# A float32 graph layer: 5 of 16 k pairs of its large product as two-by-two blocks in 7 products instead of 8

**Trace summary.** The page is one execution under the profiler, slowest core; times in us unless marked ns, Lnnn a source line. Parts: engine busy times, 40 slices in busy tenths (PEclk is TensorE's granted clock), DMA queues, the critical chain, the costliest instruction groups (busy, mean ns, idle before and its releaser), DMA issues.

```text
span 416.2 us, 5221 instructions
## 1 busy us (share of the span) xinstructions
PE 407.4 (98%) x1807; PEld 335.0 (80%) x1807; DVE 263.1 (63%) x419; ACT 203.0 (49%) x244; POOL 12.6 (3%) x19
## 2 busy tenths in 40 slices
PE   6999999999999999999999999999999999999994
PEld 4888888888888888888888888888888888888884
DVE  4899676368562866629664476636866377663265
ACT  5766654455444444445543565435634445443131
POOL 0070000000000000000000000000000000000000
PEclk9999999999999999999999999999999999999996
DMA  7998774248542484426744186433854249540000
GB/s 250 405 402 310 232 265 158 102 134 296 176 161 100 162 264 169 151 101 190 288 152 151 50 284 217 157 123 107 292 181 151 101 165 291 175 151 0 2 26 25
DMA packets 22315, 74.06 MB, mean 178 GB/s; under 512 B 2529, under 2 KB 2785, under 8 KB 22306
## 3 DMA queue, kind: packets, MB, share of 16 engines
q1 hardware_dynamic: 21746, 72.11, 49.7%
q0 software_dynamic: 560, 1.84, 1.3%
HBM read 71.83 MB, written 2.10 MB: 178 GB/s over the span
## 4 chain that ended last, share of the span: by engine, by line
PE 97%; DMA 1%; DVE 1%; SPq 0%; ACT 0%; issue 0%; DVEq 0%
PE acc L278 28%; PE acc L279 28%; PE acc L282 28%; PE mlp L298 3%; PE mlp L294 3%; PE mlp L295 3%; DMA x_in<-x 1%; PE merged L298 1%; PE merged L295 1%; PE merged L294 1%; PE turned L321 1%; DVE normed L612 0%; SPq L206 0%; DVE x_lo L529 0%; PE acc L310 0%; ACT x_hi L434 0%
## 5 line engine op out<-in xcount | busy, mean ns | idle before, releaser
L278 PE MATMUL acc<-a_hi,x_hi 128*128 128x512 f32 x512 | 200.6, 392 | 1.7 <-DVE x_lo L529 1.3
L279 PE MATMUL acc<-a_hi,x_lo 128*128 128x512 f32 x512 | 199.9, 390 | 0.0
L282 PE MATMUL acc<-a_lo,x_hi 128*128 128x512 f32 x512 | 199.4, 389 | 0.0
L543 DVE TENSOR_TENSOR a_lo<-a_in,a_hi 128x1024 fp32r<-128x1024 f32 x124 | 152.7, 1244 | 56.6 <-ACT a_hi L447 55.3
L447 ACT CAST a_hi<-a_in 128x1024 fp32r<-128x1024 f32 x124 | 127.8, 1047 | 32.9 <-DMA a_in<-adj_t 31.5
L278 PEld LDWEIGHTS acc<-a_hi,x_hi 128*128 128x128 f32 x512 | 96.1, 188 | 23.4 <-DVE x_lo L529 2.8
L282 PEld LDWEIGHTS acc<-a_lo,x_hi 128*128 128x128 f32 x512 | 96.1, 188 | 20.9 <-DVE a_lo L539 0.4
L279 PEld LDWEIGHTS acc<-a_hi,x_lo 128*128 128x128 f32 x512 | 96.1, 188 | 20.3
L463 ACT ACTIVATE h<-mlp,consts 128x512 f32<-128x512 f32 x45 | 30.9, 687 | 89.5 <-PE mlp L298 89.5
L548 DVE CAST h_hi<-h 128x512 fp32r<-128x512 f32 x60 | 25.6, 426 | 61.2 <-ACT h L463 54.2
L552 DVE TENSOR_TENSOR h_lo<-h,h_hi 128x512 fp32r<-128x512 f32 x60 | 41.5, 692 | 2.0
(11 more groups left out here) (106 smaller groups left out, 159.4 us busy)
## 6 DMA issues: line engine op xcount, KB each, us to landing
a_in<-adj_t SPq DMA_DIRECT2D x124, 512.0 KB, 4.0
x_sb<-x SPq DMA_DIRECT2D x8, 256.0 KB, 6.3
a_in<-adj_t SPq DMA_DIRECT2D x8, 256.0 KB, 5.7
x_in<-x SPq DMA_DIRECT2D x8, 256.0 KB, 6.2
out<-normed POOLq DMA_DIRECT2D x7, 256.0 KB, 5.0
consts<-wts SPq DMA_DIRECT2D x1, 516.5 KB, 6.5
out<-normed SPq DMA_DIRECT2D x2, 128.0 KB, 1.8
row_in<-bias_row SPq DMA_DIRECT2D x1, 2.5 KB
```

The lines of the kernel that those rows point to most:

```text
L278: nc.tensor.matmul(acc[b][:, :], xh, ah, start=(t == 0), stop=False)
L279: nc.tensor.matmul(acc[b][:, :], xl, ah, start=False, stop=False)
L282: last = nc.tensor.matmul(acc[b][:, :], xh, al, start=False, stop=(t == T - 1))
L543: nc.vector.tensor_tensor(a_lo[:, s, :], a_in[:, g % LOADS, :], a_hi[:, s, :].bitcast(F32), ALU.subtract).then_inc(a_lo_ready, 1)
```

**Timings so far.**

- Time, median of 3 runs: 416.77 us (416.59 to 416.88)
- The profiled execution's own time, span of its trace: 417.86 us, 416.2 us
- PE (TensorE matmul) busy: 407.4 us, 98%
- DVE (VectorE) busy: 263.1 us, 63%
- ACT (ScalarE) busy: 203.0 us, 49%
- POOL (GpSimd) busy: 12.6 us, 3%
- Share of PE in the chain of waits that ended last: 97%
- HBM read, written: 71.83 MB, 2.10 MB

**Computes.**

```python
def _cxin_conv(x, a, eps, W, b):          # once per branch, x1 and x2
    ax = a @ x                            # a: 4096x4096, x: 4096x128
    h = ax + (1.0 + eps[0]) * ax
    for i in range(3):
        h = jax.nn.relu(h @ W[i].T + b[i])
    return h
...
out1 = _cxin_conv(x1, adj, eps1, W1, b1)
out2 = _cxin_conv(x2, adj, eps2, W2, b2)
y = x1 + jnp.concatenate((out1, out2), axis=1) @ Wm.T + bm
return _layernorm(y, axis=-1)             # all float32; output 4096x128
```

**Change tried.** The chunks are taken in pairs. In 5 of the 16 k groups of a pair (a "quad") the four blocks of `adj` (two k tiles by two column halves, the two chunks) meet the four blocks of x (two k tiles by two branches) in 7 products with sums ahead and behind, where plain multiplication has 8. The other 11 groups ("units") of each chunk stay as they were, with both branches one after the other. ScalarE and VectorE split 7 blocks in a quad where they split 4; VectorE also makes four sums of blocks per quad, sums of x tiles in the first pair, and eight sums per pair behind the products. The sums of a pair take all eight PSUM banks, which layers and merges share in turns. ScalarE now writes `h_hi` of the layers from PSUM, which VectorE cast before. `1 + eps` goes into the first weights. The loop over chunks is unrolled, the ring holds 14 single blocks, and the order of quads and units differs for the first pair.

```diff
-RING = 8
+QUADS = 5
+UNITS = GROUPS - QUADS
+BLOCKS = 14
...
+FIRST_ORDER = ([("u", 0, g) for g in range(10)]
+               + [("q", None, 0), ("u", 0, 10), ("q", None, 1), ("u", 1, 0), ("q", None, 2), ("q", None, 3),
+                  ("u", 1, 1), ("q", None, 4)]
+               + [("u", 1, g) for g in range(2, UNITS)])
+ORDER = ([("u", 0, g) for g in range(6)]
+         + [("q", None, 0), ("u", 0, 6), ("q", None, 1), ("u", 0, 7), ("q", None, 2), ("u", 0, 8), ("u", 0, 9),
+            ("q", None, 3), ("q", None, 4), ("u", 0, 10)]
+         + [("u", 1, g) for g in range(UNITS)])
...
+X_AT = {0: [0], 1: [1], 2: [2], 3: [3, UNITS], 4: [4], 5: [5, UNITS + 1], 6: [6, UNITS + 2], 7: [7],
+        8: [8, UNITS + 3], 9: [9, UNITS + 4], 11: [10]}
...
+        acc = [[pb(f"acc{half}{b}") for b in range(2)] for half in range(2)]
+        z = {i: pb(f"z{i}") for i in (1, 5, 6, 7)}
...
+            def thrice(bank, xh, xl, ah, al, start, stop):
+                nc.tensor.matmul(bank, xh, ah, start=start, stop=False)
+                nc.tensor.matmul(bank, xl, ah, start=False, stop=False)
+                return nc.tensor.matmul(bank, xh, al, start=False, stop=stop)
...
+            def quad(n):
+                p, _, _, q = ITEMS[n]
+                at, pieces = AT[n].at, AT[n].pieces
+                first, final = q == 0, q == QUADS - 1
+                only = p == 0 and final
+                def product(bank, tile, block, start, stop):
+                    thrice(bank[:, :], q_hi[:, q, tile, :], q_lo[:, q, tile, :], a_hi[:, block, :], a_lo[:, block, :],
+                           start, stop).then_inc(used, 1)
+                if p == 0:
+                    pe.wait_ge(x_lo_ready, X_ORDER.index(UNITS + q) + 1)
+                pe.wait_ge(a_lo_ready, pieces + 1)
+                product(acc[0][0], 0, at[0], False, only)
+                product(z[1], 1, at[0] + 1, first, final)
+                pe.wait_ge(a_lo_ready, pieces + 2)
+                product(acc[1][0], 6, at[1], first, False)
+                pe.wait_ge(a_lo_ready, pieces + 3)
+                product(z[7], 4, at[2], first, final)
+                if first and p > 0:
+                    pe.wait_ge(y_ready, 2 * p - 1)
+                product(z[5], 3, at[2] + 1, first, final)
+                pe.wait_ge(a_lo_ready, pieces + 4)
+                if first and p > 0:
+                    pe.wait_ge(h_hi_ready[0], count(2 * p - 1, STAGES, 2))
+                product(z[6], 5, at[3], first, final)
+                product(acc[0][1], 2, at[3] + 1, False, only)
...
+            def quad_high_sums(n):
+                it = AT[n]
+                for i in range(2):
+                    act.wait_ge(sums_ready, it.sums + (1, 3)[i])
+                    act.wait_ge(used, it.need[2 + i])
+                    src = sums[:, 2 * i * COLS:2 * (i + 1) * COLS].rearrange("p (k c) -> p k c", k=2)
+                    nc.scalar.copy(blocks(a_hi, it.at[2 + i], 2), src).then_inc(a_hi_ready, 1)
+            def take_q1(p):
+                act.wait_ge(used, AT[last_item(p, "q", None)].used)
+                nc.scalar.copy(h[:, 1, :], z[1][:, :]).then_inc(q1_ready, 1)
+            def c_high(b, m):
+                act.wait_ge(c_ready[b], m + 1)
+                nc.scalar.copy(h_hi[:, b, :], h[:, b, :]).then_inc(h_hi_ready[b], 1)
+            def take_layer(b, m, l, high=True):
+                act.wait_ge(layer_done[b], count(m, LAYERS, l))
+                k = b * LAYERS + l
+                nc.scalar.activation(h[:, b, :], mlp(m, b, l)[:, :], ACT.Relu,
+                                     bias=bias_sb[:, k:k + 1]).then_inc(h_ready[b], 1)
+                if high:
+                    nc.scalar.activation(h_hi[:, b, :], mlp(m, b, l)[:, :], ACT.Relu,
+                                         bias=bias_sb[:, k:k + 1]).then_inc(h_hi_ready[b], 1)
...
+                q = g - UNITS
+                dve.wait_ge(x_loaded[i % XRING], 16 * (i // XRING + 1))
+                if q:
+                    dve.wait_ge(x_lo_ready, X_ORDER.index(g - 1) + 1)
+                nc.vector.tensor_tensor(turn_x[:, 0:2, :], src[:, 3:4, :].to_broadcast([P, 2, D]), src[:, 1:3, :],
+                                        ALU.subtract).then_inc(turn_x_ready, 1)
+                dve.wait_ge(turn_x_ready, 3 * q + 1)
+                nc.vector.tensor_tensor(turn_x[:, 2, :], src[:, 2, :], turn_x[:, 0, :],
+                                        ALU.subtract).then_inc(turn_x_ready, 1)
+                dve.wait_ge(turn_x_ready, 3 * q + 2)
+                nc.vector.tensor_tensor(turn_x[:, 3, :], src[:, 0, :], turn_x[:, 2, :],
+                                        ALU.subtract).then_inc(turn_x_ready, 1)
+                dve.wait_ge(x_hi_ready, before + 1)
+                nc.vector.tensor_tensor(q_lo[:, q, 0:3, :], src[:, 0:3, :], q_hi[:, q, 0:3, :].bitcast(F32),
+                                        ALU.subtract)
+                dve.wait_ge(x_hi_ready, before + 2)
+                nc.vector.tensor_tensor(q_lo[:, q, 3:QB, :], turn_x, q_hi[:, q, 3:QB, :].bitcast(F32),
                                         ALU.subtract).then_inc(x_lo_ready, 1)
...
+            def quad_low_plain(n):
+                it = AT[n]
+                left, right = raw(it.load), raw(it.load + 1)
+                s = (it.load % LOADS) * 2
+                for load in (it.load, it.load + 1):
+                    dve.wait_ge(a_loaded[load % LOADS], 16 * (load // LOADS + 1))
+                p, _, _, q = ITEMS[n]
+                if n == first_quad:
+                    dve.wait_ge(w_lo_ready, 1)
+                elif q == 0:
+                    dve.wait_ge(c_ready[1], 2 * p - 1)
+                else:
+                    dve.wait_ge(a_lo_ready, AT[previous_quad(n)].pieces + 3)
+                pair = sums[:, 0:2 * COLS].rearrange("p (k c) -> p k c", k=2)
+                nc.vector.tensor_tensor(pair, right[:, 1:2, :].to_broadcast([P, 2, COLS]), a_in[:, s + 1:s + 3, :],
+                                        ALU.add).then_inc(sums_ready, 1)
+                dve.wait_ge(a_hi_ready, it.pieces + 1)
+                nc.vector.tensor_tensor(blocks(a_lo, it.at[0], 2), left, blocks(a_hi, it.at[0], 2).bitcast(F32),
+                                        ALU.subtract).then_inc(a_lo_ready, 1)
+                if q:
+                    dve.wait_ge(a_lo_ready, AT[previous_quad(n)].pieces + 4)
+                dve.wait_ge(sums_ready, it.sums + 1)
+                nc.vector.tensor_tensor(part[2], part[1], left[:, 1, :], ALU.add).then_inc(sums_ready, 1)
+                dve.wait_ge(a_hi_ready, it.pieces + 2)
+                nc.vector.tensor_tensor(a_lo[:, it.at[1], :], right[:, 0, :], a_hi[:, it.at[1], :].bitcast(F32),
+                                        ALU.subtract).then_inc(a_lo_ready, 1)
+                dve.wait_ge(sums_ready, it.sums + 2)
+                nc.vector.tensor_tensor(part[3], part[2], left[:, 0, :], ALU.add).then_inc(sums_ready, 1)
+            def quad_low_sums(n, i):
+                it = AT[n]
+                dve.wait_ge(a_hi_ready, it.pieces + 3 + i)
+                src = sums[:, 2 * i * COLS:2 * (i + 1) * COLS].rearrange("p (k c) -> p k c", k=2)
+                nc.vector.tensor_tensor(blocks(a_lo, it.at[2 + i], 2), src, blocks(a_hi, it.at[2 + i], 2).bitcast(F32),
+                                        ALU.subtract).then_inc(a_lo_ready, 1)
+            def first_sums(p):
+                dve.wait_ge(q1_ready, p + 1)
+                dve.wait_ge(a_lo_ready, AT[last_item(p, "q", None)].pieces + 4)
+                dve.wait_ge(used, max(AT[last_item(p, "u", 0)].used, AT[last_item(p, "q", None)].used))
+                nc.vector.tensor_tensor(part[0], z[6][:, :], h[:, 1, :], ALU.subtract).then_inc(mixed, 1)
+                if p:
+                    dve.wait_ge(h_lo_ready[0], count(2 * p - 1, STAGES, LAYERS))
+                nc.vector.tensor_tensor(h[:, 0, :], acc[0][0][:, :], h[:, 1, :], ALU.add).then_inc(c_ready[0], 1)
+            def second_sums(p):
+                dve.wait_ge(mixed, 4 * p + 1)
+                dve.wait_ge(c_ready[0], 2 * p + 1)
+                nc.vector.tensor_tensor(part[1], z[5][:, :], part[0], ALU.add).then_inc(mixed, 1)
+                nc.vector.tensor_tensor(later[:, 0, :], z[7][:, :], part[0], ALU.add).then_inc(mixed, 1)
+                dve.wait_ge(mixed, 4 * p + 2)
+                nc.vector.tensor_tensor(h[:, 1, :], acc[0][1][:, :], part[1], ALU.subtract).then_inc(c_ready[1], 1)
+            def third_sums(p):
+                dve.wait_ge(mixed, 4 * p + 3)
+                dve.wait_ge(c_ready[1], 2 * p + 1)
+                nc.vector.tensor_tensor(later[:, 1, :], z[5][:, :], later[:, 0, :], ALU.add).then_inc(mixed, 1)
+            def later_sum(p, b, half=None):
+                cols = columns(half)
+                dve.wait_ge(mixed, 4 * p + 3 + b)
+                dve.wait_ge(h_lo_ready[b], count(2 * p, STAGES, LAYERS))
+                if b == 0 and p == PAIRS - 1:
```

(317 more changed lines are left out.)

472 lines of the change are left out of this document (218 added, 254 removed).

**Estimate beforehand.** TensorE was taken to bound the kernel: 416.8 - 13.6 saved + 8.5 in the first pair + 1 in the others, about 412 us, put at 411 as handovers may hide better; range 404 to 419 us.

**After the run.** Run time went up by 1.4%.

The kernel with the change takes 422.63 us (median of 4 runs, 421.90 to 423.23) against 416.68 us: a ratio of 1.0141, 95% interval 1.0124 to 1.0159. It is slower by 1.4%; the forecast was 411 us.

A forecast was written before the change was run, and what follows sets the result against it.

The forecast's parts named there:

- What TensorE saves: On TensorE, one product of eight dropped in 20 quads: 60 matmuls, 13.6 us, all on the path.
- Later pairs: Pairs of chunks behind the first: VectorE at some 81 us under TensorE's 96 us, 0 to 1 us of waiting a pair.
- Head and tail: Start and end of the kernel: otherwise stay as they were, no term in the sum.
- The first pair: First two chunks, no lead: VectorE at about 38 us when TensorE wants the first quad at 35; TensorE waits 7 to 10 us.
- a set of x sums: VectorE's work on x for a quad in the first two chunks: five sets, about 1.8 us each.
- GpSimd's split of the weights: In the first two chunks, GpSimd's work beside VectorE: stretched VectorE's work by 5 us before, counted again.
- The strongest way to the other side: VectorE's waits for ScalarE's casts add 1 us to all 20 quads: about 421 us; slower had 0.21.

**Why the prediction was wrong.**

The kernel became 1.4% slower (422.63 against 416.68 us): 60 dropped matmuls save 13.6 us, but its first pair of chunks lost 16.6 us more of TensorE's time than before. The main cause is the five x sets of that pair. A set is what a quad needs of x: a load of 256 KB, two casts on ScalarE, and on VectorE three short sums and two low parts. With all five sets taken out, and the quads multiplying other x tiles, the kernel took 410.69 us, 12 us less. The forecast of 411 us had the saving right and the loss at half its size.

- **What TensorE saves: right.** The prediction took 60 matmuls of 0.226 us off the path. TensorE keeps its pace of 927 matmuls in 210 us, and a later pair of chunks takes 96.49 us where two chunks took 99.48 us.
- **Later pairs: nearly right.** It gave VectorE 81 of 96 us in a pair and 0 to 1 us of waiting. VectorE is busy 174 of 210 us, 83%, and the interval of 96.49 us holds about 0.4 us more than its matmuls need. The last pair loses some 2.5 us, which the prediction did not have; 1.3 us of it are waits of TensorE for low parts from VectorE.
- **Head and tail: not as told, and luck.** It let them stay. The first main matmul came 0.6 us sooner and the stretch behind the last accumulation was 2.1 us shorter. That happens to make up for 3.7 us lost behind the first pair where 1 us was forecast. So the error of the sum, +4.0 us between the profiled executions against -4.1, is that of the first pair: 16.6 against 8.5.
- **The first pair: the step that failed.** It put VectorE at the first quad at about 38 us and TensorE at 35 us, with most of a loss of 7 to 10 us in the quads behind. In the trace VectorE begins the first quad's sums at 44.3 us, TensorE begins that quad at 47.4 us instead of the 32.4 us of a TensorE that never waits, and only some 3 us are lost in the quads. 15 us were lost ahead of them: 8.8 us in waits ahead of units, and some 3 us in half clock behind the waits.
- **What was mis-sized.** The prediction gave a set of x sums about 1.8 us of VectorE, 9 us for five. One holds VectorE 2.7 us until the next unit's low part: three short sums wait for each other, then two low parts wait for ScalarE's casts. The five held it 15.4 us, 13.2 us without what GpSimd's split of the weights added. GpSimd itself was priced about right, 5 us against some 4. The prediction also left out the loads of these sets and the early load of the weights (issued at 9.6 us, 18.0 us before): VectorE stood idle for 2.2 us at 16 us, since a load of x then landed 6.9 us after its issue.
- **VectorE's sums alone are not the 12 us.** With VectorE's part of the sets taken out and loads and casts kept, the kernel took 420.29 us, 2.3 us less by the medians (4.5 us between the profiled executions), and the first quad still started at 42.0 us: VectorE now waited for loads of x and of `adj`. With the loads and casts gone too, it started at 36.6 us. Of the 16.6 us some 4.5 stay even then: 6.7 us lost where the kernel before lost 2.2, 2.5 of them in one wait for a load of x and 2.3 in the quads. Only together do the parts of a set account for the 12 us; loads and casts were not taken out by themselves.
- **Place and ring are not it.** The same sets moved to right before their quads gave 421.32 us: the first quad started at 37.6 us, but TensorE waited between quads and VectorE ended the last quad's parts at 80.1 us, much as before the move (80.7 us). Five buffers for x in place of three gave 421.27 us. In the kernel after VectorE is busy 59.5 of the 62 us from 20 to 82 us, so moving its work gives next to nothing back.
- **Undoing it there turns the result.** With the first pair multiplied plainly, the sets kept but under later units, and everything behind left as changed, the kernel took 414.63 us, 0.9939 of the kernel before: 8 us back, though TensorE does 15 matmuls, 3.4 us, more.
- **The strongest way to the other side was named wrongly.** The prediction saw about 421 us by handovers inside all 20 quads. That the time was near is luck: the quads of later pairs hardly wait.
- **Half clock is a consequence.** Two stretches at half the granted clock follow TensorE's long waits at 18 and 36 us. Matmuls start 0.43 us apart there, the 1.2 GHz level, so they cost about 1.6 us each, part of the 15 us. With five x buffers only one such stretch came, and the time was 421.27 us.

Not settled: the other 2 us between the medians (executions of the kernel before alone ran from 415.81 to 419.98 us), where the rest of the last pair's 2.5 us comes from, how the 12 us of the sets split, and whether more x buffers would help once VectorE's sums are gone. With the sums alone taken out, ten runs spread from 417.38 to 421.29 us, so the 2.3 us are rough.

**What to carry to other kernels.**

Count the stages that fill the pipeline apart from those that repeat: an engine at 62% on average, together with the loads that feed it, was the bound in the first 80 us, when it also split x and made its sums, with no lead to spend. Fewer products pay only where the engine that makes the extra operands has room at that moment; here that is from the second pair on. Price chains of short operations by start-to-start times with their handovers, and price their loads too, since here the next limit stood right behind the one that was taken away.

**What the runs showed of the hardware.**

Two 128x512 float32 operations back to back on VectorE start 0.60 us apart, while one record lasts 0.69 us. So adding up records for a busy VectorE would count too much. The Trainium skill, "VectorE: DVE Perf Modes", section on the TRN2 errata, gives (N+151)/0.96 ns for one float32 `tensor_tensor` addition, 691 ns at N = 512. The record agrees.

While GpSimd split the weights (31.4 to 36.1 us), VectorE's 128x512 split of x took 1.53 us instead of 0.68 us and its 128x256 sum 2.61 us instead of 0.42 us, about 3 us together. Beside GpSimd's split of the bias rows (17.2 to 19.5 us) another split of x took 1.87 us. The Trainium skill, "GPSIMD Engine Reference", section Key points, says that GpSimd shares its SBUF interfaces with VectorE and contends with instructions that have two SBUF inputs. The trace agrees.
